# A recurrent column scan: seven matmul passes a half step in place of nine, with one wrap piece made by GpSimd

## The edit

The weights of the current column for the gates r and z go into the edge matrices. The edge operand becomes two tiles, each with two parities: `upper_e` holds the current column of blocks 0 and 1 and, on block 3, the wrap piece for block 0; `lower_e` holds the current column of blocks 2 and 3 and, on block 0, the wrap piece for block 3. SyncE brings the current columns there by DMA, from `columns`, two steps ahead. Each edge product is two matmuls of 64 output channels. ScalarE copies the upper piece from the state; GpSimd makes the lower one as `mix - keep`, the same subtraction as VectorE's of the new state, before it adds the state to the image.

```diff
             return spec[:, off - HB:off]
 
         state = [scan_buf() for _ in range(2)]
-        sedge = [scan_buf() for _ in range(2)]
+
+        upper_e = spec[:, off:off + 4 * HB]
+        lower_e = spec[:, off + 4 * HB:off + 8 * HB]
+        off += 8 * HB
+
+        def edges_of(h, parity):
+            at_ = (2 * h + parity) * HB
+            return upper_e[:, at_:at_ + HB], lower_e[:, at_:at_ + HB]
+
         gr, gz, gn, pre1, pre2, keep, mix = [[scan_buf() for _ in range(2)] for _ in range(7)]
         columns = work[:, 0:B * ROWS]
 
...
                 lo, up = max(0, hi - 1), min(HM, hi + 2)
                 sp.dma_start(sv[C * hi:C * hi + C, 0:3, C * lo:C * up],
                              scan_wi[:, :, C * (lo - hi + 1):C * (up - hi + 1)]).then_inc(scan_w_in, 16)
-                sp.dma_start(sv[C * hi:C * hi + C, 6:9, C * hi:C * hi + C], scan_wh).then_inc(scan_w_in, 16)
-            sp.dma_start(sv[0:C, 3:6, 0:C], scan_wi[:, :, 2 * C:3 * C]).then_inc(scan_w_in, 16)
-            sp.dma_start(sv[C:2 * C, 3:6, P - C:P], scan_wi[:, :, 0:C]).then_inc(scan_w_in, 16)
+                sp.dma_start(sv[C * hi:C * hi + C, 3:5, C * hi:C * hi + C], scan_wh[:, 0:2]).then_inc(scan_w_in, 16)
+                sp.dma_start(sv[C * hi:C * hi + C, 6, C * hi:C * hi + C], scan_wh[:, 2]).then_inc(scan_w_in, 16)
+            sp.dma_start(sv[P - C:P, 3:6, 0:C], scan_wi[:, :, 2 * C:3 * C]).then_inc(scan_w_in, 16)
+            sp.dma_start(sv[0:C, 3:6, P - C:P], scan_wi[:, :, 0:C]).then_inc(scan_w_in, 16)
             sp.dma_start(kept[:, :], const_d[:, 0:sum(KEPT_COLS.values())]).then_inc(const_in, 16)
             sp.dma_start(forward_m, const_d[:, sum(KEPT_COLS.values()):]).then_inc(const_in, 16)
+
+            def current(h, w, parity):
+
+                up, lo = edges_of(h, parity)
+                for to, q in ((up, slice(0, P // 2)), (lo, slice(P // 2, P))):
+                    sp.dma_start(to[q], columns[q, ds(w * (2 * HB) + h * HB, HB)]).then_inc(cur_in[h][parity], 16)
+
+            sp.wait_ge(pads_zeroed, 12)
+            sp.wait_ge(columns_ready, B // 2)
+            current(0, 1, 1)
+            current(0, 2, 0)
+            sp.wait_ge(columns_ready, B)
+            sp.wait_ge(last_columns, 1)
+            current(1, 1, 1)
+            current(1, 2, 0)
+            with sp.Fori(0, (W - 4) // 2) as i:
+                for k in range(2):
+                    for h in range(2):
+                        sp.wait_ge(z_sum[h], i * 2 + (k + 1))
+                        current(h, i * 2 + (k + 3), (k + 1) % 2)
+            for h in range(2):
+                sp.wait_ge(z_sum[h], W - 3)
+                current(h, W - 1, 1)
 
             sp.wait_ge(state_ready[0], W)
             sp.wait_ge(state_ready[1], W)
...
                                             ALU.mult, ALU.add).then_inc(norm_pool, 1)
 
             pool.wait_ge(scan_zeroed, 1)
-            pool.wait_ge(pads_zeroed, 10)
+            pool.wait_ge(pads_zeroed, 12)
             for u in range(GB):
                 normalise_parts(0, u, True)
             for t in range(GB, B):
                 normalise_parts(t // GB, t % GB)
 
             pool.wait_ge(norm_pool, 3 * B)
-            with pool.Fori(0, W) as w:
-                for h in range(2):
-                    pool.wait_ge(state_ready[h], w + 1)
-                    col = image[:, h * (B // 2 * ROWS):(h + 1) * (B // 2 * ROWS)] \
-                        .rearrange("p (n w) -> p n w", w=W)[:, :, ds(w, 1)]
-                    nc.gpsimd.tensor_tensor(col, col, state[h].unsqueeze(2), ALU.add).then_inc(added[h], 1)
+            def lower_edge(h, parity):
+                return edges_of(h, parity)[1].rearrange("p (b h) -> p b h", h=H4)[0:C, :, 0:H4 - 1]
+
+            def below(buf):
+                return buf.rearrange("p (b h) -> p b h", h=H4)[0:C, :, 1:H4]
+
+            def add_state(h, w):
+                col = image[:, h * (B // 2 * ROWS):(h + 1) * (B // 2 * ROWS)] \
+                    .rearrange("p (n w) -> p n w", w=W)[:, :, ds(w, 1)]
+                nc.gpsimd.tensor_tensor(col, col, state[h].unsqueeze(2), ALU.add).then_inc(added[h], 1)
+
+            def scan_step(h, w, parity):
+                pool.wait_ge(keep_ready[h], w)
+                pool.wait_ge(mix_ready[h], w)
+                nc.gpsimd.tensor_tensor(lower_edge(h, parity), below(mix[h]), below(keep[h]),
+                                        ALU.subtract).then_inc(lower_ready[h], 1)
+                pool.wait_ge(state_ready[h], w + 1)
+                add_state(h, w)
+
+            for h in range(2):
+                pool.wait_ge(state_ready[h], 1)
+                nc.gpsimd.tensor_copy(lower_edge(h, 1), below(state[h])).then_inc(lower_ready[h], 1)
+                add_state(h, 0)
+            with pool.Fori(0, W // 2 - 1) as i:
+                for k in range(2):
+                    for h in range(2):
+                        scan_step(h, i * 2 + (k + 1), k)
+            for h in range(2):
+                scan_step(h, W - 1, 0)
 
 
             pool.wait_ge(t_done, 8)
...
 
             def from_column(h, w):
 
-                for g, bank in ((0, 0), (1, 1), (2, 3)):
-                    mm(psum[:, 4 * h + bank, 0:HB], sv[:, 6 + g, :], columns[:, ds(w * (2 * HB) + h * HB, HB)],
-                       start=True, stop=bank == 3)
+                mm(psum[:, 4 * h + 3, 0:HB], sv[:, 6, :], columns[:, ds(w * (2 * HB) + h * HB, HB)],
+                   start=True, stop=True)
 
             def banks_free(h, w):
-                pe.wait_ge(r_gate[h], w - 1)
-                pe.wait_ge(z_gate[h], w - 1)
                 pe.wait_ge(reset_done[h], w - 1)
 
-            def from_state(h, w):
+            def from_state(h, w, parity, nth):
                 pe.wait_ge(state_ready[h], w)
                 for g in (0, 2, 1):
-                    mm(psum[:, 4 * h + g, 0:HB], sv[:, g, :], state[h], start=g == 2, stop=False)
-                pe.wait_ge(sedge_ready[h], w * 2)
+                    mm(psum[:, 4 * h + g, 0:HB], sv[:, g, :], state[h], start=True, stop=False)
+                pe.wait_ge(cur_in[h][parity], nth * 32)
+                pe.wait_ge(sedge_ready[h], w)
+                pe.wait_ge(lower_ready[h], w)
                 for g, s in ((0, r_sum), (2, n_sum), (1, z_sum)):
-                    mm(psum[:, 4 * h + g, 0:HB], sv[:, 3 + g, :], sedge[h], start=False, stop=True).then_inc(s[h], 1)
-
-            pe.wait_ge(scan_w_in, 16 * 10)
+                    for i, e in enumerate(edges_of(h, parity)):
+                        o = slice(i * (P // 2), (i + 1) * (P // 2))
+                        last = mm(psum[o, 4 * h + g, 0:HB], sv[:, 3 + g, o], e, start=False, stop=True)
+                    last.then_inc(s[h], 1)
+
+            pe.wait_ge(scan_w_in, 16 * 14)
             pe.wait_ge(columns_ready, B // 2)
             pe.wait_ge(conv_added, 2 * B)
             from_column(0, 1)
-            from_state(0, 1)
+            from_state(0, 1, 1, 1)
             pe.wait_ge(columns_ready, B)
             pe.wait_ge(last_columns, 1)
             pe.wait_ge(stat1, (NG - 1) * KGN + steps_all(GB - 1) + steps_all(1))
             from_column(1, 1)
-            from_state(1, 1)
+            from_state(1, 1, 1, 1)
             banks_free(0, 2)
             from_column(0, 2)
 
-            def scan_step(w):
-                from_state(0, w)
+            def scan_step(w, parity, nth):
+                from_state(0, w, parity, nth)
                 banks_free(1, w)
                 from_column(1, w)
-                from_state(1, w)
+                from_state(1, w, parity, nth)
                 banks_free(0, w + 1)
                 from_column(0, w + 1)
 
 
             with pe.Fori(0, (W - 4) // 4) as i:
                 for k in range(4):
-                    scan_step(i * 4 + (k + 2))
-            scan_step(W - 2)
-            from_state(0, W - 1)
+                    scan_step(i * 4 + (k + 2), k % 2, i * 2 + (1 + (k + 1) // 2))
+            scan_step(W - 2, 0, W // 2 - 1)
+            from_state(0, W - 1, 1, W // 2)
             banks_free(1, W - 1)
             from_column(1, W - 1)
-            from_state(1, W - 1)
+            from_state(1, W - 1, 1, W // 2)
 
 
             bw = by_w.rearrange("p (c m e) -> p m c e", m=P, e=2)
...
                     bias=sh1[:, GB - 1:GB]).then_inc(columns_ready, 1)
 
 
-            def state_edges(h, w):
+            def state_edges(h, w, parity):
                 act.wait_ge(state_ready[h], w + 1)
                 s = state[h].rearrange("p (b h) -> p b h", h=H4)
-                e = sedge[h].rearrange("p (b h) -> p b h", h=H4)
-                a(e[0:C, :, 1:H4], s[P - C:P, :, 0:H4 - 1], ACT.Copy).then_inc(sedge_ready[h], 1)
-                a(e[C:2 * C, :, 0:H4 - 1], s[0:C, :, 1:H4], ACT.Copy).then_inc(sedge_ready[h], 1)
+                up = edges_of(h, parity)[0].rearrange("p (b h) -> p b h", h=H4)
+                a(up[P - C:P, :, 1:H4], s[P - C:P, :, 0:H4 - 1], ACT.Copy).then_inc(sedge_ready[h], 1)
 
```

(32 more changed lines are left out.)

## What the kernel has to compute

```python
def _cell(prev_col, cur_col, weight_ih, bias_ih, weight_hh, bias_hh):
    pad = jnp.pad(prev_col, ((0, 0), (1, 1), (0, 0)))
    x = jnp.concatenate([pad[:, :-2], pad[:, 1:-1], pad[:, 2:]], axis=-1)
    i_vals = jnp.einsum('bhk,ok->bho', x, weight_ih) + bias_ih
    h_vals = jnp.einsum('bhc,oc->bho', cur_col, weight_hh) + bias_hh
    r_i, z_i, n_i = jnp.split(i_vals, 3, axis=-1)
    r_h, z_h, n_h = jnp.split(h_vals, 3, axis=-1)
    r = jax.nn.sigmoid(r_i + r_h)
    z = jax.nn.sigmoid(z_i + z_h)
    n = jnp.tanh(n_i + r * n_h)
    return n * z + cur_col * (1.0 - z)
...
x = x + _L0_conv_ref(_gn(x), ...)
x = x + _L1_conv_ref(_gn(x), ...)   # the scan: new_col = _cell(carry, cur_col), W = 64 columns
x = x + _L2_conv_ref(_gn(x), ...)
x = x + _L3_conv_ref(_gn(x), ...)
```

## The kernel as it stood

| | before |
|---|---|
| median of 3 runs | 680.45 us (679.02 to 680.67) |
| profiled execution | 681.49 us, span 679.7 us |
| TensorE busy over the span | 613.1 us (90%) |
| VectorE, ScalarE, GpSimd busy | 486.0, 494.9, 215.3 us |
| from 200 to 300 us: TensorE, VectorE, ScalarE, GpSimd busy | 100.00, 66.59, 85.09, 26.83 us |
| granted TensorE clock from 200 to 300 us | 1.00 |
| SyncE's issue of one small weight DMA, at 13 to 18 us | 0.60 to 0.66 us |

### One profiled run, no edit

The page is one execution under the profiler, slowest core; times in us unless marked ns, Lnnn a source line. Parts: engine busy times, 40 slices in busy tenths (PEclk is TensorE's granted clock), DMA queues, the critical chain, the costliest instruction groups (busy, mean ns, idle before and its releaser), DMA issues.

```text
span 679.7 us, 18532 instructions
## 1 busy us (share of the span) xinstructions
PE 613.1 (90%) x6608; PEld 532.3 (78%) x6608; DVE 486.0 (72%) x1275; ACT 494.9 (73%) x1059; POOL 215.3 (32%) x250
## 2 busy tenths in 40 slices
PE   4689879799999999999999999998778777799996
PEld 2223223499999999999999989998757666699996
DVE  5477684556666666666666668889889989957776
ACT  2345667878888888888888897787739997774442
POOL 6464645012222222222222222203286553302200
PEclk9799898989999999999999999999999998899999
DMA  7700000000000000000000030000215655302215
GB/s 255 283 1 0 1 0 1 1 1 0 0 0 0 0 0 0 0 0 0 0 0 0 0 126 1 1 0 1 88 39 189 217 192 178 124 1 122 110 78 186
DMA packets 10975, 37.35 MB, mean 55 GB/s; under 512 B 2992, under 2 KB 5296, under 8 KB 10048
## 3 DMA queue, kind: packets, MB, share of 16 engines
q1 hardware_dynamic: 9856, 36.71, 15.3%
q10 hardware_dynamic: 672, 0.15, 0.1%
q0 software_dynamic: 416, 0.07, 0.1%
HBM read 28.53 MB, written 8.39 MB: 54 GB/s over the span
## 4 chain that ended last, share of the span: by engine, by line
PE 70%; DVE 16%; ACT 6%; issue 5%; POOL 2%; DVEq 1%; ACTq 0%; POOLq 0%
PE psum L576 13%; PE psum L573 12%; PE psum L562 12%; PE psum L538 8%; DVE work L311 6%; PE psum L648 5%; PE psum L786 4%; PE psum L802 4%; PE psum L664 3%; ACT work L316 2%; PE psum L775 2%; PE psum L632 2%; DVE small L1103 2%; PE psum L706 1%; DVE spec L335 1%
## 5 line engine op out<-in xcount | busy, mean ns | idle before, releaser
L443 POOL TENSOR_TENSOR image<-image,spec 128x128 f32 x128 | 70.9, 554 | 209.1 <-DVE spec L1220 192.7
L576 PE MATMUL psum<-spec,matrices 128*128 128x128 f32 x756 | 110.9, 283 | 1.4 <-ACT spec L885 1.4
L538 PE MATMUL psum<-spec,matrices 128*64 128x512 f32 x384 | 94.6, 651 | 15.2 <-ACT spec L827 7.5
L573 PE MATMUL psum<-spec,matrices 128*128 128x128 f32 x756 | 105.8, 276 | 1.9 <-DVE spec L1200 1.9
L562 PE MATMUL psum<-work,matrices 128*128 (+1 forms) x756 | 105.7, 276 | 0.0
L706 PE MATMUL psum<-work 128*32 128x128 f32 x2368 | 75.1, 282 | 24.8 <-ACT work L316 23.3
L573 PEld LDWEIGHTS psum<-spec,matrices 128*128 128x128 f32 x756 | 95.2, 193 | 2.0 <-DVE spec L1200 2.0
L576 PEld LDWEIGHTS psum<-spec,matrices 128*128 128x128 f32 x756 | 95.1, 193 | 1.7 <-ACT spec L885 1.7
L562 PEld LDWEIGHTS psum<-work,matrices 128*128 128x128 f32 x756 | 95.2, 193 | 0.0
L706 PEld LDWEIGHTS psum<-work 128*32 128x32 f32 x2368 | 66.0, 113 | 33.7 <-issue 28.4
L538 PEld LDWEIGHTS psum<-spec,matrices 128*64 128x64 f32 x384 | 30.0, 148 | 73.3 <-issue 66.1
(11 more groups left out here) (138 smaller groups left out, 981.3 us busy)
## 6 DMA issues: line engine op xcount, KB each, us to landing
work<-w_dram SPq DMA_DIRECT2D x33, 512.0 KB, 3.4
image<-x_dram SPq DMA_DIRECT2D x3, 2048.0 KB, 11.6
out_dram<-image SPq DMA_DIRECT2D x3, 2048.0 KB, 6.3
image<-x_dram SPq DMA_DIRECT2D x4, 512.0 KB, 5.9
work<-w_dram SPq DMA_DIRECT2D x1, 2048.0 KB, 8.1
out_dram<-image SPq DMA_DIRECT2D x4, 512.0 KB, 2.9
kept<-const_dram SPq DMA_DIRECT2D x1, 192.0 KB, 9.7
matrices<-const_dram SPq DMA_DIRECT2D x1, 132.0 KB, 5.9
```

The costliest lines, as they stand in the source:

```text
L443: nc.gpsimd.tensor_tensor(col, col, state[h].unsqueeze(2), ALU.add).then_inc(added[h], 1)
L538: last_mm = mm(psum[o, n % 4, :], cv[:, kx, o], rows_[:, 8 * half:8 * half + 8, kx:kx + W], start=kx == 0, stop=kx == 2)
L573: mm(psum[:, 4 * h + g, 0:HB], sv[:, g, :], state[h], start=g == 2, stop=False)
L576: mm(psum[:, 4 * h + g, 0:HB], sv[:, 3 + g, :], sedge[h], start=False, stop=True).then_inc(s[h], 1)
```

## A guess before measuring

TensorE was taken to bound the scan, then VectorE and ScalarE: 126 half steps x 0.225 us saved = 28 us, less about 3 us at the start, takes 680 us to 655 us, range 645 to 668.

## On the chip

Run time went down by 2.7%.

The kernel after takes 662.06 us (median of 4 runs, 659.57 to 663.67), the kernel before 680.11 us beside it: ratio 0.973, 95% interval 0.9703 to 0.9757. The profiled execution has a span of 661.8 us, 17.9 us less than before. Two of the four executions after, at a mean granted clock of 0.983 in place of 0.974, took about 3.6 us less than the other two (659.57 and 660.55 us); the profiled one is of the other two.

A forecast was written before the change was run, and what follows sets the result against it.

The forecast's parts named there:

- Two passes fewer are worth 0.45 us a half step: In the scan, TensorE's nine passes become seven, 64-wide pairs costing one pass each: 1.60 us a half step, 0.45 less.
- VectorE and ScalarE come next, at 1.825 us a half step: In the scan, once TensorE is relieved, the fixed order of VectorE and ScalarE sets the half step at 1.825 us.
- A copy off ScalarE frees 0.225 us ahead of the tanh: Ahead of the tanh, 0.34 and 0.25 us of slack shrinks to about 0.07: 0.225 us saved a half step.
- The start of the scan costs 3 us: At the scan's start, the first current columns travel by DMA ahead of the first edge products, costing about 3 us.
- The other side: In the scan, 64-wide matmuls at 128 columns don't overlap: 2.28 us a half step, 709 us; slower by over 0.3%: 0.09.
- The DMAs and GpSimd's piece: In the scan, two DMAs a half step, about 0.6 us of issue each, fit in 1.8 us; GpSimd's piece is in time.

## Looking back

### Why the prediction was nearly right, and where it was off

655 us was forecast (645 to 668) and 662.06 us measured, so the saving was 18.1 us and not 25.

**The main cause.** TensorE was the whole chain in the scan, and two full-width passes fewer, together with one wrap piece moved from ScalarE to GpSimd, made the half step shorter: 2.05 us before, 1.90 us after. That is a third of the 0.45 us that the two passes cost, because the change from full-width to 64-wide products and back takes 0.33 us in each half step. With the current column's product left out as well, the pace gave way again, to 1.85 us and 654.7 us in all, so TensorE is what binds the kernel after too.

**Two passes fewer are worth 0.45 us a half step.** This step failed. It took the price of 64-wide pairs from the convolution, where one pair follows another, and put it into a stream where full-width and 64-wide products alternate. The pairs do run side by side: three pairs alone took 0.66 us, three full-width products 0.68. But a stream of four full-width products and three pairs took 1.89 us against 1.56 for its parts, and with runs twice as long the loss fell to half a group: each round trip between the widths costs 0.32 to 0.33 us. Going to full width costs 0.19 us of it, going to 64 wide 0.14. So the change bought 0.45 us and paid back 0.30, and the half step fell by 0.15 us (2.047 to 1.898). The Trainium skill, in TensorEngine Tiling (Array Packing), Key Properties, says that changing the tiling mode, and not just the tile, drains TensorE; by that rule the loss goes by the number of mode changes, and the runs agree, with 0.33 us for the two changes of a group. The drain itself isn't in the profile, which shows the weight loader idle for 0.17 us and the first loads of each width no longer ahead of their matmuls. Register work is ruled out: with a fixed column address the kernel took 663.36 us and the 0.17 us stayed.

**VectorE and ScalarE come next, at 1.825 us a half step.** The number was near the truth, the path only in part. With six passes on TensorE the half step is 1.85 us. Most of the chain is then one half's own recurrence, 3.64 us from new state to new state (1.82 a half step), which runs through TensorE's state products and first edge product too. VectorE's fixed order, with half steps of 1.74 us at the shortest, is the chain only where its loop turns, once in six half steps, and there it takes 2.07 us. So 1.825 us was close by luck. As a forecast of the half step it fell short all the same: TensorE at 1.898 us lies above it, and 126 x (1.898 - 1.825) = 9.2 us is more than the whole 7 us by which the saving came out smaller.

**A copy off ScalarE frees 0.225 us ahead of the tanh.** The wait there did go: the tanh starts 0.03 us after the sum, where it was 0.34 and 0.25 us and 0.07 was forecast to be left. But the copy is worth more elsewhere. With both copies back on ScalarE and the seven passes kept, the kernel took 684.08 us, because the edge products waited for the second copy in a ring of 2.08 us through two sigmoids and two copies. Before, TensorE's own 2.05 us just covered that: the second copy was done 0.06 us before the weights of the edge products began to load. So the seven passes alone give no gain. GpSimd's piece with the nine passes was not run; that it would give none either is argued from TensorE alone, which was busy for 100.00 us of 100.

**The start of the scan costs 3 us.** It did not: the first new state came 1.2 us earlier. The transfers for the first edge products were asked for at 104 us, 30 us ahead. Of the 1.2 us, 0.4 stood ahead of the scan already (its first state was copied at 132.1 us in place of 132.5); the rest is put down, from the timelines and not from a run of its own, to ScalarE's copies, one fewer ahead of the first edge products and one fewer ahead of the first tanh. This error of 4.2 us hid part of the other one. The sum closes so: the scan gave 18.4 us where 28.4 were forecast, 10.0 less; the start gave back 4.2; the later stages of the profiled execution took 1.7 us more, of which the cause stays open. That is 7.5 us short of the 25.4 forecast, and 17.9 us less in the profiled span.

**The other side.** The rival had the pairs one after the other, 2.28 us and 709 us. They overlap: three pairs took 0.66 us. The DMAs and GpSimd's piece were in time, as forecast: the transfers landed 1.8 us after they were issued, two steps ahead, and the piece was done 0.78 us ahead of the edge products in the half step read.

### What to carry to other kernels

When products are packed into narrower tiles of the array, count the changes between widths in the stream and not only the passes; here a round trip cost 0.33 us, more than a whole pass of 0.225. Keep products of one width together, so that one round trip serves more work: twice as long a run halved the loss. And when a binding engine is relieved, walk every ring that passes through it, and remove the next one in the same change: seven passes without GpSimd's piece gained nothing, as a ring through ScalarE was only 0.06 us from closing.

### What the runs showed of the hardware

- Products of 128 x 64 weights on both halves of the array, at 128 float32 columns, take 0.22 us a pair, as one full-width product does (0.225); the granted clock was 1.00, its 2.4 GHz level.
- A change from 64-wide to full-width products costs 0.19 us, one the other way 0.14, with no waits around them and a granted clock of 1.00. The profile puts it down as longer first matmuls, or as idle weight loading after nothing ("issue"); TensorE reads as 100% busy meanwhile, 100.00 us of 100.
- GpSimd's 32 x 120 subtraction takes 474 ns, and doubling GpSimd's load left VectorE's instruction beside it at 292 ns.
